# State-space stage: GpSimd multiplies two states at a time by C and takes a third B product; convolution, gate and state sums are reordered on TensorE

## The chip, the cores and the metric

One NeuronCore of a Trainium2 chip runs the whole program. The metric is device time in microseconds (us) from start to end of one execution. The engines are TensorE (PE in the profile; PEld is its weight load), VectorE (DVE), ScalarE (ACT), GpSimd (POOL) and SyncE (SP, which issues the DMAs). Each has its own instruction queue, works through it in order, and waits for the others on semaphores.

## What is computed

Two layers follow one another on an input of 8 images, 64 channels, 128x128. The first is an attention block on the image pooled to 64x64, followed by a bilinear upsampling. The second, which the change touches, is a state-space scan (Mamba) over all 131,072 tokens as one sequence, with 128 inner channels and 16 states for each channel:

```
xz = u @ in_proj_w.T
xh, z = xz[:, :d_inner], xz[:, d_inner:]
xc = silu(conv_b + sum_k shift(xh, k) * conv_w[:, k])      # 4 taps
dbc = xc @ x_proj_w.T                                      # dt (4), B (16), C (16)
delta = softplus(dt @ dt_proj_w.T + dt_proj_b)
A = -exp(A_log)
h_t = h_(t-1) * exp(delta_t * A) + (delta_t * xc_t) * B_t  # per channel and state
y_t = h_t @ C_t
y = (y + xc * D) * silu(z)
p = layernorm(y @ out_proj_w.T @ proj_w.T + proj_b)
out = silu(p) + u
```

## The kernel before, in words

`attention_phase` runs first and is not touched. `mamba_phase` then takes the tokens in 256 tiles of 512 (`TB`), 128 channels on the partitions. The four compute engines each run a loop over 8 images, 16 pairs of tiles (`PAIRS`) and the two tiles of a pair, written out as Python functions of a step number n, 0 to 15, one step for each state. Alongside step n of a tile every engine also does the part of the next tiles' preparation (`prep`) and of the last tile's ending (`post`) that is written for that n. The body of the loop goes from step 13 (`K`) of one tile to step 12 of the next. `prep(n - S)` with n from 13 to 15 is `prep` of -3, -2, -1.

For state n of tile g the work is this:

- TensorE spreads row n of B over the 128 partitions into one of four PSUM banks, `bbank[n % 4]` (`spread_b`, L1443). It does so three steps ahead (`AHEAD`) and must wait until the scan of state n-4 has freed the bank.
- VectorE multiplies that bank by `du` = delta * xc in place (L1198, one step ahead of its scan).
- ScalarE computes the decay exp(delta * A) into one of eight `da` buffers, four steps ahead (`LEAD`, L1343).
- VectorE scans: h = decay * h + input along the 512 tokens (`tensor_tensor_scan`, L1219), from the last column of the state's previous tile.
- GpSimd multiplies h by the row of C that a DMA has spread over the partitions (`cc`), into one of eight `pr` buffers (L1129).
- TensorE adds `pr` to `ybank` with an identity matrix (`add_state`, L1453), three steps later (`LAG`). Before state 0's sum it adds the skip xc * D (L1451), which waits for `yb` of the tile before.

Two states, 10 and 15 (`POOL_B`), take another way. Their rows of B come through the same DRAM buffer and DMA as C (rows S and following of `cc`), GpSimd multiplies them by `du` into `dbp` (L1118) at steps 2 and 10 of the same tile (`AT_STEP`), and since their bank is not used for B, ScalarE writes their decay into it (L1338), in its own step n. `FIRST_AT` and `DECAY_AT` count from `TURN`, ScalarE's order, how many decays must be done before a scan.

The rest of a tile: TensorE makes the upsampled tokens at step 13 (`prep(-3)`, L1395), ScalarE copies them out at step 15 (`prep(-1)`, L1256 to L1262). TensorE's convolution as two fp32 matmuls and the gate z of the tile before as a third stand in `prep(0)` (L1401 to L1406). ScalarE's Silu of both is in `prep(1)` (L1268, L1273), with the activation table's change on either side. TensorE's `prep(3)` makes delta's and B's and C's projections (L1409, L1411). ScalarE's `prep(4)` takes them from PSUM and runs the softplus chain (Abs, cast, Exp, copy of C to `ct`, two Identities, Ln; L1280 to L1297). GpSimd finishes it at steps 7 and 8 (L1090, L1095), VectorE makes delta (`dl`, L1177) after step 11, and GpSimd `du` after step 12 (L1099), which the next tile's first product waits for. `yb`, the gated y, is VectorE's after step 3 (L1184) and needs all 16 sums of its tile. GpSimd adds the residual after step 4 (L1111).

SyncE's queue: for each tile it waits for `ct`, writes it to DRAM, reads it back spread over 128 partitions in four DMAs of four rows and one with the B rows, loads the next tokens, waits for the residual and stores the output.

Of the kernel before, what the change touches and what calls it, by code (L numbers as in the profile page):

```python
# [18 lines left out]
ALU = mybir.AluOpType  # L19
# [859 lines left out]
K = 13  # L879
LEAD = 4  # L880
AHEAD = 3
LAG = 3


POOL_B = (10, 15)
AT_STEP = {2: 0, 10: 1}
NB = len(POOL_B)
OWN = [n for n in range(S) if n not in POOL_B]
TURN = [n if n in POOL_B else n - LEAD + 0.5 for n in range(S)]
FIRST_AT = [sum(max(0, 1 + math.floor((TURN[n] - other) / S)) for other in TURN) for n in range(S)]  # L890
DECAY_AT = [sum(1 + math.floor((TURN[n] - other) / S) for other in TURN) for n in range(S)]

# [1 line left out]
def mamba_phase(nc, zn, crow, small, sel, up, out):  # L894
# [5 lines left out]
    with ExitStack() as ctx:  # L900
# [53 lines left out]
        h = sb("h", [P, S, TB])  # L954
        da = sb("da", [P, 8, TB])
        cc = [sb(f"cc{i}", [P, S + NB, TB]) for i in range(2)]
        dbp = sb("dbp", [P, NB, TB])
        pr = sb("pr", [P, 8, TB])

        bbank = [psum(f"bbank{i}") for i in range(4)]  # L960
# [62 lines left out]
        @block.sync  # L1023
        def _(sp):
            sp.dma_start(wt[:, 0:P], small[:, 0:P]).then_inc(small_in, 16)
            sp.dma_start(wt[:, P:], small[:, P + skip:NCOL]).then_inc(small_in, 16)
            sp.dma_start(selb[:, :, :].rearrange("p n m -> p (n m)"), sel).then_inc(small_in, 16)

            def load(tau, t, par):
                for k in range(3):  # L1030
                    sp.dma_start(zw[par][:, k, :], zn[bass.ds(HEAD + tau * P + 64 * (k - 1), P), :])\
                      .then_inc(zw_in[par], 16)
                sp.dma_start(upw[par][:, :], up[bass.ds(t * P, P), :]).then_inc(zw_in[par], 16)

            def spread(tau, par, count, first):

                sp.wait_ge(ct_done, tau + 1)
                sp.dma_start(crow[par, :].rearrange("(n t) -> n t", t=TB), ct)\
                  .then_inc(c_out[par], 16)
                if not first:  # L1040
                    sp.wait_ge(prod_done, (tau - 1) * S)
                sp.wait_ge(c_out[par], count * 16)
                for k in range(4):
                    sp.dma_start(cc[par][:, 4 * k:4 * k + 4, :].rearrange("p n t -> p (n t)"),
                                 crow[par:par + 1, 4 * k * TB:(4 * k + 4) * TB].broadcast_to([P, 4 * TB]))\
                      .then_inc(c_in[par][k], 16)
                if not first:
                    sp.wait_ge(dbp_done, (tau - 1) * NB)
                sp.dma_start(cc[par][:, S:S + NB, :].rearrange("p n t -> p (n t)"),
                             crow[par:par + 1, S * TB:(S + NB) * TB].broadcast_to([P, NB * TB]))\  # L1050
                  .then_inc(b_in[par], 16)

            sp.sem_inc(out_dma[1], 16)
            load(0, 0, 0)
            load(1, 1, 1)
            for tau in (0, 1):
                spread(tau, tau, 1, True)
                sp.wait_ge(u_mm, tau + 1)
                load(tau + 2, tau + 2, tau)
            with sp.Fori(0, B) as b:  # L1060
                with sp.Fori(0, PAIRS) as i:
                    for s in range(2):
                        g = b * TPI + i * 2 + s
                        spread(g + 2, s, b * PAIRS + i + 2, False)

                        sp.wait_ge(u_mm, g + 3)
                        load(g + 4, i * 2 + s + 4, s)

                        sp.wait_ge(add_done, g + 2)
                        sp.dma_start(out[b, :, bass.ds((i * 2 + s) * TB, TB)], ot[s][:, :])\  # L1070
                          .then_inc(out_dma[s], 16)
            for s in range(2):
                sp.wait_ge(out_dma[s], 16 * (TILES // 2 + s))

            for s in range(2):
                sp.wait_ge(zw_in[s], 64 * (TILES // 2 + 2))
                for k in range(4):
                    sp.wait_ge(c_in[s][k], 16 * (TILES // 2 + 1))
                sp.wait_ge(b_in[s], 16 * (TILES // 2 + 1))

        @block.gpsimd
        def _(pool):
            def prep(n, tau, par):
                if n == 7:

                    pool.wait_ge(ev_done, tau + 1)
                    pool.wait_ge(ed_done, tau + 1)
                    pool.wait_ge(l2_done, tau)
                    pool.sem_inc(pool_passed, 1)
                    pool.tensor_tensor(cv[:, :], ed[:, :], ev[:, :], ALU.subtract).then_inc(cv_done, 1)  # L1090
                if n == 8:
                    pool.wait_ge(cv_done, tau + 1)
                    pool.wait_ge(lv_done, tau + 1)
                    pool.wait_ge(dl_done, tau)
                    pool.tensor_tensor(l2[:, :], lv[:, :], cv[:, :], ALU.subtract).then_inc(l2_done, 1)  # L1095
                if n == 12:
                    pool.wait_ge(dl_done, tau + 1)
                    pool.wait_ge(xc_done, tau + 1)
                    pool.tensor_tensor(du[par][:, :], dl[par][:, :], xc[par][:, :], ALU.mult).then_inc(du_done, 1)  # L1099

            def post(n, g, s, k):
                if n == 4:
                    residual(g, 1 - s, k)

            def residual(g, par, k):

                pool.wait_ge(so_done, g + 1)
                pool.wait_ge(ures_done, g)

                pool.wait_ge(out_dma[par], k * 16)  # L1110
                pool.tensor_tensor(ot[par][:, :], so[:, :], ures[par][:, :], ALU.add).then_inc(add_done, 1)  # L1111

            def inputs(k, g, par, count, first):

                pool.wait_ge(b_in[par], count * 16)
                if not first:
                    pool.wait_ge(scan_done, (g - 1) * S + POOL_B[k] + 1)
                pool.tensor_tensor(dbp[:, k, :], cc[par][:, S + k, :], du[par][:, :], ALU.mult).then_inc(dbp_done, 1)  # L1118

            def step(n, g, par, count, first):  # L1120
                c = g * S + n
                if n in AT_STEP:
                    inputs(AT_STEP[n], g, par, count, first)
                if n % 4 == 0:
                    pool.wait_ge(c_in[par][n // 4], count * 16)
                pool.wait_ge(scan_done, c + 1)
                if not first or n >= 8:
                    pool.wait_ge(sum_mm, c - 7)
                pool.tensor_tensor(pr[:, n % 8, :], h[:, n, :], cc[par][:, n, :], ALU.mult).then_inc(prod_done, 1)  # L1129

            for n in range(K):
                prep(n, 0, 0)
            for n in range(K):
                step(n, 0, 0, 1, True)
                prep(n, 1, 1)
            with pool.Fori(0, B) as b:
                with pool.Fori(0, PAIRS) as i:
                    for s in range(2):
                        g = b * TPI + i * 2 + s
                        for n in range(K, S):  # L1140
                            step(n, g, s, None, False)
                        for n in range(K):
                            step(n, g + 1, 1 - s, b * PAIRS + i + s + 1, False)
                            post(n, g, s, b * PAIRS + i)
                            prep(n, g + 2, s)
            residual(TILES, 1, TILES // 2)

        @block.vector
        def _(dve):
# [51 lines left out]
            def step(n, g, par, first):  # L1201
# [11 lines left out]

                    dve.wait_ge(prod_done, c - S + 1)
                if n in POOL_B:
                    decay, inp = bbank[n % 4][:, :], dbp[:, POOL_B.index(n), :]
                else:
                    decay, inp = da[:, n % 8, :], bbank[n % 4][:, :]
                dve.tensor_tensor_scan(h[:, n, :], decay, inp, h[:, n, TB - 1:TB],  # L1219
# [21 lines left out]
        def _(act):  # L1241
# [101 lines left out]
                act.activation(to, dl[par][:, :], ACT.Exp, scale=a[:, n:n + 1]).then_inc(da_done, 1)  # L1343

            def step(n, g, par, first):
                if n in POOL_B:
                    decay(n, g, par, first)
                if n + LEAD < S:
                    if n + LEAD not in POOL_B:
                        decay(n + LEAD, g, par, first)  # L1350
                else:
                    decay(n + LEAD - S, g + 1, 1 - par, False)
# [25 lines left out]
        def _(pe):  # L1378
# [8 lines left out]
            def prep(n, tau, par, count, start=False):  # L1387
                if n == -3:
# [6 lines left out]
                            mm = pe.matmul(ubank[64 * half:64 * half + 64, lo:hi], zw[par][:, k, :],  # L1395
                                           upw[par][:, lo:hi], start=True, stop=True)
                    mm.then_inc(u_mm, 1)
                if n == 0:
                    pe.wait_ge(u2_done, tau * 2 + 2)
                    pe.wait_ge(dl_done, tau)  # L1400
                    pe.matmul(vbank[:, :], tapw[:, 0, :], u2[par][:, 2:2 + TB], start=True, stop=False)  # L1401
# [54 lines left out]
            def step(n, g, par, first):  # L1456
# [2 lines left out]
                else:  # L1459
                    spread_b(n + AHEAD - S, g + 1, 1 - par, False)  # L1460

                if n >= LAG:
                    if n > LAG:
                        if n == LAG + 1:
                            add_state(0, g, par)
                        add_state(n - LAG, g)
                elif not first:
                    add_state(n - LAG + S, g - 1)

            for n in range(-3, K):  # L1470
                prep(n, 0, 0, 1, True)
# [123 lines left out]
```

## Time and profile before

| | |
|---|---|
| median of 3 runs | 11294.72 us (11294.07 to 11296.56) |
| profiled execution, its time | 11295.56 us |
| its span, first to last instruction | 11293.7 us |
| mean granted TensorE clock | 0.995 |
| busy over the span | PE 92%, DVE 85%, ACT 69%, POOL 71% |

The page cuts the span into 40 slices. GpSimd's are full from slice 13 on and DMA's at about four tenths: from there on, some 3,740 us into the span, it is the state-space stage. The shares over the whole span mix the two layers, so the change is to be read from that stage alone. Lengths of neighbouring instructions overlap a little on one engine, so what an instruction costs its engine is the distance from its start to the start of the next, not its length.

### The profile page before, as it was taken

The numbers are of one execution on the slowest core, as the hardware profiler recorded it, in microseconds if no ns is written. First come the engines' busy times: TensorE is split into PE (matmuls) and PEld (weight loads), VectorE is DVE, ScalarE is ACT, GpSimd is POOL, SyncE is SP. The second block draws the span as 40 slices with busy tenths as digits, with TensorE's granted clock in tenths as the row PEclk, the third lists the DMA queues.
The fourth block names the chain that finished last, engine by engine and source line by source line (L and its number), as shares of the span: only waits on it lengthen the run. The fifth ranks groups of instructions, "written<-read, shape, count | busy, mean of one in ns | idle before, by whom it ended". The sixth has DMA issues, their size and how long they took to land.

```text
span 11293.7 us, 162217 instructions
## 1 busy us (share of the span) xinstructions
PE 10443.9 (92%) x35555; PEld 3854.4 (34%) x35816; DVE 9586.9 (85%) x12534; ACT 7753.8 (69%) x12782; POOL 8018.2 (71%) x6496
## 2 busy tenths in 40 slices
PE   5999999999999899999999999999999999999998
PEld 2333333333333333333333333333333333333333
DVE  6555555555555799999999999999999999999999
ACT  2434444344343688888888888888888888888888
POOL 6143141340400699999999999999999999999999
PEclk9999999999999999999999999999999999999999
DMA  2011011010100344444444444444444444444444
GB/s 64 11 26 33 3 33 33 3 33 11 26 3 3 137 186 176 177 186 172 181 185 171 184 181 173 185 178 176 186 174 179 186 171 182 182 171 185 179 174 186
DMA packets 408766, 1435.32 MB, mean 127 GB/s; under 512 B 180387, under 2 KB 180515, under 8 KB 268199
## 3 DMA queue, kind: packets, MB, share of 16 engines
q1 hardware_dynamic: 408486, 1431.85, 34.0%
q8 instruction: 145, 2.38, 0.1%
q14 instruction: 135, 1.10, 0.0%
HBM read 1380.04 MB, written 51.62 MB: 127 GB/s over the span
## 4 chain that ended last, share of the span: by engine, by line
DVE 25%; issue 24%; PE 8%; ACT 5%; POOL 3%; DVEq 2%; POOLq 0%; ACTq 0%; DMA 0%; SPq 0%
DVE bbank L1198 12%; DVE h L1219 10%; POOL e L1095 3%; PE vbank L1402 2%; PE vbank L1401 2%; PE ybank L1453 2%; DVE qn L1188 2%; ACT L1276 1%; ACT sz L1273 1%; PE ubank L1405 1%; PE bbank L1443 1%; ACT da L1343 1%; ACT so L1311 1%; DVE dl L1177 1%; DVE yb L1184 1%
## 5 line engine op out<-in xcount | busy, mean ns | idle before, releaser
L1129 POOL TENSOR_TENSOR pr<-h,cc 128x512 f32<-128x512 f32 x4109 | 5154.4, 1270 | 543.0 <-DVE h L1219 542.2
L1219 DVE TENSOR_TENSOR_SCAN h<-da,h,bbank 128x512 f32<-128x512 f32 x3596 | 4502.1, 1263 | 0.0
L1453 PE MATMUL ybank<-pr,m_small 128*128 128x512 f32 x8212 | 4141.7, 595 | 0.6 <-POOL pr L1129 0.6
L1343 ACT ACTIVATE da<-dl,a 128x512 f32<-128x512 f32 x3599 | 2445.5, 713 | 148.6 <-DVE dl L1177 138.6
L368 DVE TENSOR_REDUCE mpart<-s 128x1 f32<-128x512 f32 x2048 | 1344.7, 685 | 1364.3 <-PE s L688 1357.7
L1198 DVE TENSOR_TENSOR bbank<-bbank,du 128x512 f32<-128x512 f32 x3597 | 2421.2, 673 | 4.4 <-POOL du L1099 2.4
L638 ACT ACTIVATE prob<-st 128x512 f32<-128x512 f32 x2048 | 1102.4, 595 | 1889.4 <-PE st L820 1855.9
L1443 PE MATMUL bbank<-bcs,selb 96*128 96x512 bf16 x3598 | 1387.4, 386 | 473.9 <-DVE h L1219 467.3
L1453 PEld LDWEIGHTS ybank<-pr,m_small 128*128 128x128 f32 x8212 | 1519.5, 191 | 830.0 <-POOL pr L1129 378.1
L297 POOL TENSOR_TENSOR qm<-qf,qh 128x512 bf16<-128x512 f32 x56 | 64.9, 1159 | 2044.4 <-ACT qh L613 2044.3
L1443 PEld LDWEIGHTS bbank<-bcs,selb 96*128 96x128 bf16 x3598 | 345.4, 96 | 2191.8 <-DVE h L1219 1790.0
L711 PE MATMUL ob<-prob,vv 128*64 128x512 f32 x4096 | 1039.4, 610 | 0.0
L820 PE MATMUL st<-qf,kt 64*128 64x512 f32 x3584 | 917.1, 590 | 0.0
L688 PE MATMUL s<-ka,qm 128*128 128x512 bf16 x2048 | 776.9, 379 | 41.4 <-issue 40.6
L687 PE MATMUL s<-ka,qh 128*128 128x512 bf16 x1787 | 688.0, 385 | 51.9 <-DVE mpart L368 51.5
L1219 DVE TENSOR_TENSOR_SCAN h<-bbank,h,dbp 128x512 f32<-128x512 f32 x513 | 652.6, 1272 | 56.7 <-ACT bbank L1343 56.7
L1090 POOL TENSOR_TENSOR ed<-ed,av 128x512 f32<-128x512 f32 x258 | 328.4, 1273 | 474.3 <-ACT ed L1295 474.3
L1268 ACT ACT_TABLE_LOAD x258 | 331.0, 1283 | 478.7 <-PE vbank L1402 476.4
L1118 POOL TENSOR_TENSOR dbp<-cc,du 128x512 f32<-128x512 f32 x514 | 653.1, 1271 | 4.4 <-DMA cc<-c_rows 4.4
L687 PEld LDWEIGHTS s<-ka,qh 128*128 128x128 bf16 x2048 | 197.4, 96 | 1058.4 <-DVE mpart L368 506.0
L816 PE MATMUL st<-mneg,erow 64*128 64x512 bf16 x2048 | 398.4, 385 | 33.3 <-DVE mneg L380 32.1
L820 PEld LDWEIGHTS st<-qf,kt 64*128 64x128 f32 x3584 | 346.4, 189 | 155.8 <-issue 132.7
(164 smaller groups left out, 12470.9 us busy)
## 6 DMA issues: line engine op xcount, KB each, us to landing
cc<-c_rows SPq DMA_DIRECT2D x1032, 1024.0 KB, 8.1
cc<-c_rows SPq DMA_DIRECT2D x258, 512.0 KB, 11.5
upw<-up SPq DMA_DIRECT2D x260, 256.0 KB, 10.3
xin<-x SPq DMA_DIRECT2D x128, 512.0 KB, 6.6
out<-ot SPq DMA_DIRECT2D x256, 128.0 KB, 2.3
zw<-zn_tokens SPq DMA_DIRECT2D x780, 32.0 KB, 10.5
c_rows<-crows SPq DMA_DIRECT2D x258, 36.0 KB
zn_tokens<-znb SPq DMA_DIRECT2D x64, 128.0 KB, 2.0
```

The lines of the kernel that those rows point to most:

```text
L368: dve.tensor_reduce(mpart[:, qb * 8 + kc:qb * 8 + kc + 1], s1[t % 2][:, :], AX.X, ALU.max).then_inc(s1_max, 1)
L638: act.activation(prob[t % 8][:, :], st[t % 4][:, :], ACT.Exp).then_inc(exp_done, 1)
L687: pe.matmul(s1[t % 2][:, :], qh[:, q], keys, start=True, stop=False)
L688: pe.matmul(s1[t % 2][:, :], qm[:, q], keys, start=False, stop=True).then_inc(s1_mm, 1)
L711: mm = pe.matmul(ob[64 * half:64 * half + 64, :], vv[p][:, k + half, C:2 * C], prob[(k + half) % 8][:, :], start=(k == 0), stop=(k == KT - 2))
L820: pe.matmul(banks[half][:, :], kt[p][lo:lo + 64, t * P:t * P + P], queries(p, j, lo, lo + 64), start=False, stop=True).then_inc(st_mm, 1)
L1129: pool.tensor_tensor(pr[:, n % 8, :], h[:, n, :], cc[par][:, n, :], ALU.mult).then_inc(prod_done, 1)
L1198: dve.tensor_tensor(bbank[n % 4][:, :], bbank[n % 4][:, :], du[par][:, :], ALU.mult)\
L1219: dve.tensor_tensor_scan(h[:, n, :], decay, inp, h[:, n, TB - 1:TB], ALU.mult, ALU.add).then_inc(scan_done, 1)
L1343: act.activation(to, dl[par][:, :], ACT.Exp, scale=a[:, n:n + 1]).then_inc(da_done, 1)
L1443: pe.matmul(bbank[n % 4][:, :], selb[:, n, :], bcs[par][:, :], start=True, stop=True)\
L1453: pe.matmul(ybank[:, :], w("ident"), pr[:, n % 8, :], start=False, stop=(n == S - 1))\
```

## The change

`POOL_B` becomes three states, 8, 12 and 15. Their B products are made by GpSimd at steps 0, 2 and 10, in place in `cc`, not in `dbp`, which goes away together with SyncE's wait for it. ScalarE makes these states' decays one step earlier. GpSimd's C products are made for two states at once, 128x1024, after the odd state's scan. TensorE adds two states at even steps, four and three steps behind, and its convolution and gate move from `prep(0)` to `prep(-1)`, step 15 of the tile ahead.

```diff
-LAG = 3
-POOL_B = (10, 15)
-AT_STEP = {2: 0, 10: 1}
+LAG = 4
+POOL_B = (8, 12, 15)
+AT_STEP = {0: 0, 2: 1, 10: 2}
 NB = len(POOL_B)
 OWN = [n for n in range(S) if n not in POOL_B]
-TURN = [n if n in POOL_B else n - LEAD + 0.5 for n in range(S)]
+TURN = [n - 1 if n in POOL_B else n - LEAD + 0.5 for n in range(S)]
...
-        dbp = sb("dbp", [P, NB, TB])
...
-                if not first:
-                    sp.wait_ge(dbp_done, (tau - 1) * NB)
                 sp.dma_start(cc[par][:, S:S + NB, :].rearrange("p n t -> p (n t)"),
...
                 pool.wait_ge(b_in[par], count * 16)
-                if not first:
-                    pool.wait_ge(scan_done, (g - 1) * S + POOL_B[k] + 1)
-                pool.tensor_tensor(dbp[:, k, :], cc[par][:, S + k, :], du[par][:, :], ALU.mult).then_inc(dbp_done, 1)
+                pool.wait_ge(du_done, g + 1)
+                pool.tensor_tensor(cc[par][:, S + k, :], cc[par][:, S + k, :], du[par][:, :],
+                                   ALU.mult).then_inc(dbp_done, 1)
...
-                if n % 4 == 0:
+                if n % 2 == 0:
+                    return
+                if n % 4 == 1:
                     pool.wait_ge(c_in[par][n // 4], count * 16)
                 pool.wait_ge(scan_done, c + 1)
                 if not first or n >= 8:
                     pool.wait_ge(sum_mm, c - 7)
-                pool.tensor_tensor(pr[:, n % 8, :], h[:, n, :], cc[par][:, n, :], ALU.mult).then_inc(prod_done, 1)
+                pair = slice((n - 1) % 8, (n - 1) % 8 + 2)
+                pool.tensor_tensor(pr[:, pair, :], h[:, n - 1:n + 1, :], cc[par][:, n - 1:n + 1, :], ALU.mult)\
+                    .then_inc(prod_done, 2)
...
-                    decay, inp = bbank[n % 4][:, :], dbp[:, POOL_B.index(n), :]
+                    decay, inp = bbank[n % 4][:, :], cc[par][:, S + POOL_B.index(n), :]
...
-                if n in POOL_B:
-                    decay(n, g, par, first)
+                if n + 1 in POOL_B:
+                    decay(n + 1, g, par, first)
...
-                if n == 0:
+                if n == -1:
                     pe.wait_ge(u2_done, tau * 2 + 2)
                     pe.wait_ge(dl_done, tau)
                     pe.matmul(vbank[:, :], tapw[:, 0, :], u2[par][:, 2:2 + TB], start=True, stop=False)
...
-                if n >= LAG:
-                    if n > LAG:
-                        if n == LAG + 1:
-                            add_state(0, g, par)
-                        add_state(n - LAG, g)
-                elif not first:
+                if n % 2 == 0 and n >= LAG:
+                    add_state(n - LAG, g, par)
+                    add_state(n - LAG + 1, g)
+                elif n % 2 == 0 and not first:
                     add_state(n - LAG + S, g - 1)
+                    add_state(n - LAG + S + 1, g - 1)
```

## Rows read from the trace of the kernel before

**Rows 1.** Busy us by engine (and instructions) in a stretch; columns: stretch, length, engines.
```profile
6000.00:7000.00 1000.00, 924.40 (x2595) 350.40 (x2594) 992.46 (x1127) 828.03 (x1334) 928.33 (x752) 1.00 0.46 179
```
**Rows 2.** Groups by line, same stretch: busy us, mean ns | idle before, releasers.
```profile
L1129 POOL TENSOR_TENSOR pr<-h,cc 128x512 f32<-128x512 f32 x547 | 686.1, 1270 | 72.6 <-DVE h L1219 72.6
...
L1198 DVE TENSOR_TENSOR bbank<-bbank,du 128x512 f32<-128x512 f32 x478 | 321.7, 673 | 0.0
```
**Rows 3.** One line, whole span: min/median/max ns, first and last start us.
```profile
L1184 DVE TENSOR_TENSOR yb<-ybank,sz x256: 653/660/669, 3800.0 to 11269.1; 128x512 f32<-128x512 f32 x128
```
**Rows 4.** The page's costliest groups, whole span, columns as in rows 2.
```profile
L1219 DVE TENSOR_TENSOR_SCAN h<-bbank,h,dbp 128x512 f32<-128x512 f32 x513 | 652.6, 1272 | 56.7 <-ACT bbank L1343 56.7
```
**Rows 5.** Timeline, VectorE: start us, length us, instruction, count, [idle before <-releaser].
```profile
6014.66 2.43 DVE L1219 TENSOR_TENSOR_SCAN h<-da,h,bbank 128x512 f32<-128x512 f32 x2
...
6017.68 1.27 DVE L1219 TENSOR_TENSOR_SCAN h<-bbank,h,dbp 128x512 f32<-128x512 f32 x1
6018.87 0.67 DVE L1198 TENSOR_TENSOR bbank<-bbank,du 128x512 f32<-128x512 f32 x1
6019.45 1.27 DVE L1219 TENSOR_TENSOR_SCAN h<-da,h,bbank 128x512 f32<-128x512 f32 x1
...
6034.21 2.44 DVE L1219 TENSOR_TENSOR_SCAN h<-da,h,bbank 128x512 f32<-128x512 f32 x2
...
6037.68 1.28 DVE L1219 TENSOR_TENSOR_SCAN h<-bbank,h,dbp 128x512 f32<-128x512 f32 x1 [0.44 <-ACT bbank L1343]
```
**Rows 6.** Timeline, GpSimd.
```profile
6012.10 3.72 POOL L1129 TENSOR_TENSOR pr<-h,cc 128x512 f32<-128x512 f32 x3
...
6017.01 3.72 POOL L1129 TENSOR_TENSOR pr<-h,cc 128x512 f32<-128x512 f32 x3
```
**Rows 7.** One tile's instructions, attention layer, GpSimd's 128x1024; columns as rows 3.
```profile
L247 POOL TENSOR_TENSOR rowsum<-xin x56: 2339/2347/2621, 166.4 to 2874.0; 128x1024 f32<-128x1024 f32 x56
...
L281 POOL TENSOR_TENSOR rowsum<-xin x8: 2337/2440/2635, 18.9 to 81.0; 128x1024 f32<-128x1024 f32 x8
```
**Rows 8.** Timeline, TensorE: spread, state sum, convolution, gate, spread.
```profile
6015.98 0.39 PE L1443 MATMUL bbank<-bcs,selb 96*128 96x512 bf16 x1 [0.16 <-DVE h L1219]
6016.20 1.02 PE L1453 MATMUL ybank<-pr,m_small 128*128 128x512 f32 x2
...
6020.10 1.02 PE L1401 MATMUL vbank<-u,tapw 128*128 128x512 f32 x2
6020.96 1.02 PE L1402 MATMUL vbank<-u,tapw 128*128 128x512 f32 x2
6021.91 1.12 PE L1405 MATMUL ubank<-u,m_small 64*128 64x512 f32 x2
6022.96 0.39 PE L1443 MATMUL bbank<-bcs,selb 96*128 96x512 bf16 x1
```
**Rows 9.** Timeline, ScalarE, in two neighbouring tiles.
```profile
6016.47 0.58 ACT L1262 COPY u<-ubank 64x512 f32<-64x512 f32 x1
...
6022.13 1.28 ACT L1268 ACT_TABLE_LOAD   x1 [3.72 <-PE vbank L1402]
...
6026.61 1.95 ACT L1343 ACTIVATE da<-dl,a 128x512 f32<-128x512 f32 x3
...
6036.88 0.68 ACT L1343 ACTIVATE bbank<-dl,a 128x512 f32<-128x512 f32 x1
...
6057.61 0.56 ACT L1284 CAST bcs<-ubank 96x512 bf16<-96x512 f32 x1
...
6061.25 0.71 ACT L1343 ACTIVATE da<-dl,a 128x512 f32<-128x512 f32 x1
...
6062.57 0.71 ACT L1343 ACTIVATE da<-dl,a 128x512 f32<-128x512 f32 x1
```
**Rows 10.** DMA, 6000 to 6100 us in 40 slices: busy tenths, GB/s.
```profile
DMA  0279999400000589999000002399999000002799
GB/s 0 67 242 410 423 423 397 137 0 0 0 0 7 110 347 416 423 419 364 13 0 0 0 0 48 71 393 423 423 421 320 0 0 0 0 0 67 236 410 426
```

More of the change, by code:

```diff
@@ L1140, in _ @@
                         for n in range(K, S):
-                            step(n, g, s, None, False)
+                            step(n, g, s, b * PAIRS + i + 1, False)
                         for n in range(K):
```

## Prediction

> **What bounds the kernel now.** I read the busy time by stretch first, then the groups by line, then the timelines of two neighbouring tiles. In 1000 us of the state-space stage VectorE is busy 992.46, GpSimd 928.33, TensorE 924.40, ScalarE 828.03 [rows 1]. VectorE is the bound, and GpSimd and TensorE stand 7% behind it, so little can be handed to them. A tile takes (11269.1 - 3800.0) / 255 = 29.29 us, from `yb` to `yb` [rows 3]. In it GpSimd works 0.92833 x 29.29 = 27.2 and TensorE 27.1. GpSimd's C products wait only for scans and VectorE's B products for nothing [rows 2]. VectorE's one regular wait is for a decay that ScalarE writes into a bank: 56.7 us in all [rows 4], or 0.22 per tile, taken as 0.44 in every second tile, at state 10 [rows 5]. So the floor of a tile is what VectorE issues, and the change is worth what it takes off that, as long as no other queue becomes late.
>
> **The B product taken off VectorE.** From scan to scan without a product is 1.19 us (6017.68 to 6018.87), and a product adds 6018.87 to 6019.45 = 0.58 [rows 5]. One product fewer: -0.58 per tile. Its mean length, 0.673 [rows 2], overlaps its neighbours and would count too much.
>
> **The decays one step earlier.** The wait for state 10's decay goes, -0.22 per tile, if the new ones come in time. What is late next is state 8: ScalarE reaches its decay after state 10's, behind the softplus chain, and VectorE reaches scan 8 after a step without a product. That is the tightest place, so I time it from the start of scan 14, the last release in this loop.
>
> On VectorE, two scans of 2.43 with the last 1.26 long put scan 14 at 6015.83 and scan 15 at 6017.68, 1.85 later; from there to scan 8 (6034.21) are 16.53, less the 0.58 removed: 17.80 [rows 5].
>
> On TensorE the spread of state 1 follows scan 14's start by 6015.98 - 6015.83 = 0.15. A spread takes 0.22 (6015.98 to 6016.20), an fp32 matmul pair 0.86 (6020.10 to 6020.96), the second convolution matmul ahead of the gate 0.95, the gate 1.05 [rows 8]. In the new order come: spread 0.22, sums 10 and 11 1.72, spread 0.22, convolution 1.81, gate 1.05, spread 0.22, sums 12 and 13 1.72, two spreads 0.44, sums 14 and 15 1.72, spread 0.22, delta's projection 0.86, and B's and C's, which ends 1.02 after its start. With the 0.15 this makes 11.37. It is queue order, not waits: each scan named in it ends earlier than that.
>
> On ScalarE the cast starts some 0.04 later (an estimate: Silu follows the same kind of matmul so), decay 9 comes 6061.25 - 6057.61 = 3.64 behind it, the slot after the Relu another 1.32, and a further decay (1.95 - 0.71) / 2 = 0.62; state 8's lasts 0.68 and the scan started 6037.68 - 6037.56 = 0.12 after such a decay ended [rows 5, 9]. Sum 11.37 + 0.04 + 3.64 + 1.32 + 0.62 + 0.68 + 0.12 = 17.79, against VectorE's 17.80: a tie. With some twenty terms rounded to 0.01 to 0.05 and the order in a queue never quite as drawn, I give it -0.4 to +0.55, and take a stall of 0.05 per tile, nearest to the rows.
>
> ScalarE itself isn't late there although one tile in two changes its table only after the convolution (1.28) [rows 9]: Silu, gate, Silu, table and two decays, not three as before, end about 10.0 after scan 14, half a us ahead of delta's projection (10.5). That is what the earlier convolution buys. The new place also makes each bank decay wait for a scan one nearer (state 8's for scan 4), which ended over 4 us before ScalarE gets there, so nothing behind it is held. Its own wait, for the token copies, is covered: they end at 6016.47 + 0.58 = 6017.05, 1.22 after scan 14 [rows 9], and nothing between `dl` and scan 14 changes for them, while TensorE wants them at 0.15 + 0.22 + 1.72 + 0.22 = 2.31. Without that cover, all TensorE work behind it, the spread of state 3 first, would move by the lateness less 1.1.
>
> **GpSimd.** Four instructions lie between 6012.10 and 6017.01, so one costs 1.227 [rows 6]. Before, 22 per tile (16 C, 2 B, 4 others) make 27.0, near the 27.2 above. After, 7 single ones make 8.59, and 8 pairs come. No row shows this pair. The nearest are the pooling sums of 128x1024, two full fp32 operands: 2.34 at best, 2.44 and 2.35 in the median, 2.635 at worst [rows 7]; less the 0.04 of overlap, 2.30 to 2.59. Without any saving it is 2 x 1.227 = 2.45. I take 2.30, the 56-fold median, because GpSimd's length in this stage hardly varies beside VectorE (mean 1.270) [rows 2]. Then 8 x 2.30 + 8.59 = 27.0, and 28.2 at 2.45, under the 28.5 that VectorE needs. The pairing pays for the added product, but at 2.45 just so.
>
> Inside the tile the longest queue is pair 6-7, `cv`, `l2`, pair 8-9, B of 15, pair 10-11, `du`: released by scan 7, it takes 3 x 2.30 + 4 x 1.227 + 0.1 = 11.9, and VectorE's next product wants `du` 12.45 after scan 7 (scans 8 to 14 with five products, and `dl` and `qn` at an estimated 0.6 each, a product's length less the overlap: 7 x 1.19 + 5 x 0.58 + 1.2). Cover 0.5 at 2.30, 0.1 at 2.45, and 0.3 per tile lost at 2.59. `l2` is ready 1.7 ahead of `dl`. B of 8 and 12 are done 3.6 and 7.1 after scan 15, long before their scans at 14.7 and 21.8. A pair starts only after the odd state's scan; behind it in the queue stand the single instructions just timed, and TensorE's sums wait for it (below).
>
> **TensorE.** It loses one spread (0.22) of 27.1. The sums wait for pairs: pair 10-11 ends 10.65 after scan 7 ends, sum 10 is wanted at 11.6; pair 14-15 ends 2.4 after scan 15 and its sums are wanted 4.5 after; pair 8-9 ends late enough to hold TensorE for about 1 us, but at step 12, ahead of a wait for scan 12 that is there anyway. Behind each such wait stand the next spreads, with VectorE behind them. Moving convolution and gate evens this: the spread of state 4 now comes behind 2.9 us of them, and in the new order ends 0.8 ahead of its product; `yb` has its last sum 0.6 ahead. So: no cost, from 0 to +0.2.
>
> **DMA.** One more row adds 256 KB per tile. Transfers run some 17 of 29 us and end near 6018.9, at 423 GB/s while they run [rows 10], so 0.6 us more. The B rows come last and are wanted at step 0, about 2.4 after scan 15's end (6018.9), not at step 2. With a tile 0.75 shorter about 1 us of cover is left, and the copy to `ct` is some 0.9 earlier. No cost; without cover GpSimd waits, and it has 1.3 free in a tile. SyncE's dropped wait was met already by its wait for the C products. The in-place write and the wait for `du`, GpSimd's own of steps before, cost nothing.
>
> **Sum.** 0.58 x 256 = 148 and 56.7 together are 205, less 0.05 x 256 = 13: 192. The profiled execution took 11295.56 (span 11293.7 and 1.9 around it; 0.8 above the median): 11295.56 - 192 = 11103.
>
> **A rule against it.** GpSimd pays 1.227 where VectorE pays 0.58 [rows 5, 6], so a product moved costs twice what it saves unless the pairs pay for it or time is idle. The Trainium skill, GPSIMD Engine Reference, section Engine selection, says to keep elementwise work on VectorE, as GpSimd is about 2x slower with two inputs. The trace agrees on the ratio, 2.1, but 7% of GpSimd is free [rows 1]. If none of it could be used and the pairs saved nothing, the move would cost 1.227 - 0.58 = 0.65 per tile, and the time would be 11295.56 + 0.65 x 256 = 11462: the far end of rival 2.
>
> **Rivals.**
> 1. State 8's decay binds. ScalarE would come 0.2 to 0.55 late in each tile: 11090 + 256 x 0.2 to 0.55 = 11141 to 11231. For it: the tie above, and the same kind of wait in the trace now. Against: ScalarE's slack ahead of the projection.
> 2. GpSimd becomes the bound, and the kernel slower. It decides where a pair costs (29.29 - 8.59) / 8 = 2.59 or more; at 2.65 the tile is 29.8 and the time about 11424 (up to 11462, above). For it: the worst sum of rows 7 lies exactly there. Against: medians of 2.35 and 2.44, and a steady 1.27 here.
> 3. The product goes and its time doesn't: TensorE's queue, in order behind pairs or the moved convolution, takes the 0.58 back, and only part of the 0.22 is won: 11235 to 11300. For it: 94% busy after the change. Against: the covers of 0.6 to 1.1 above.
>
> **How the numbers follow.** Forecast (stall 0 to 0.2, 11078 to 11141): 0.58. Rival 1: 0.22. Rival 3: 0.12, of which 0.05 within 0.2% (22 us, about what a measurement of this kernel tells from no change). Rival 2: 0.08, slower. Faster 0.87, same 0.05, slower 0.08. The range covers forecast and rival 1: 11075 to 11230.
>
> **What would show it.** After, a tile of about 28.55 from `yb` to `yb`; 13 B products per tile on VectorE; pairs 2.3 to 2.35 long; VectorE busy 99%, and its idle time, if any, before scan 8 with ScalarE's bank decay as releaser (rival 1), before the first B product with `du` (rival 2), or before B products with TensorE's spread (rival 3). ScalarE's wait for the convolution, up to 3.72 now, shrinks by some 2. I am wrong if the pair takes more than 2.45, or if VectorE waits in more than one place.

## The result and the profile after

The changed kernel takes 11115.4 us (11112.59 to 11117.08, 4 runs) beside 11295.64 of the kernel before, a ratio of 0.9839 with a 95% interval of 0.9825 to 0.9854. The forecast was 11103, with a range of 11075 to 11230. The profiled execution took 11117.08, its span 11115.4.

Busy time by stretch, columns as in [rows 1]:

```profile
6000.00:7000.00 1000.00, 925.63 (x2626) 361.11 (x2627) 996.68 (x1121) 853.53 (x1365) 956.16 (x526) 1.00 0.50 193
```

The line of the gated y, columns as in [rows 3]:

```profile
L1185 DVE TENSOR_TENSOR yb<-ybank,sz x256: 653/656/692, 3805.3 to 11091.2; 128x512 f32<-128x512 f32 x128
```

The page's costliest groups that answer to [rows 2, 4]:

```profile
L1129 POOL TENSOR_TENSOR pr<-h,cc 128x1024 f32<-128x1024 f32 x2054 | 4843.2, 2358 | 300.4 <-DVE h L1220 151.7
...
L1199 DVE TENSOR_TENSOR bbank<-bbank,du 128x512 f32<-128x512 f32 x3340 | 2240.1, 671 | 7.5 <-PE bbank L1444 4.5
...
L1220 DVE TENSOR_TENSOR_SCAN h<-bbank,h,cc 128x512 f32<-128x512 f32 x770 | 980.8, 1274 | 26.3 <-ACT bbank L1344 2.1
```

From one gated y to the next, a tile now takes (11091.2 - 3805.3) / 255 = 28.572 us, against 29.291 [rows 3]: 0.719 less, 184 us over 256 tiles. The first tile's gated y comes 5.3 us later than before, so the profiled executions differ by less, 178.5. VectorE is busy 996.68 of 1000, up from 992.46 [rows 1], with 3340 products in place of 3597. GpSimd's pair takes 2.358 us. TensorE is busy 925.63, nearly as before (924.40).

The timelines of VectorE, ScalarE, TensorE and GpSimd in one tile, start and length in us, the wait before in brackets:

```profile
6010.49 2.43 DVE L1220 TENSOR_TENSOR_SCAN h<-da,h,bbank 128x512 f32<-128x512 f32 x2
6012.85 0.66 DVE L1199 TENSOR_TENSOR bbank<-bbank,du 128x512 f32<-128x512 f32 x1
6013.61 1.28 DVE L1220 TENSOR_TENSOR_SCAN h<-bbank,h,cc 128x512 f32<-128x512 f32 x1
...
6023.13 2.44 DVE L1220 TENSOR_TENSOR_SCAN h<-da,h,bbank 128x512 f32<-128x512 f32 x2
6025.49 0.67 DVE L1199 TENSOR_TENSOR bbank<-bbank,du 128x512 f32<-128x512 f32 x1
6026.08 1.27 DVE L1220 TENSOR_TENSOR_SCAN h<-bbank,h,cc 128x512 f32<-128x512 f32 x1
```

```profile
6000.08 1.28 ACT L1269 ACT_TABLE_LOAD   x1 [1.79 <-PE vbank L1403]
...
6007.22 0.58 ACT L1285 CAST bcs<-ubank 96x512 bf16<-96x512 f32 x1 [0.25 <-PE ubank L1412]
...
6010.88 0.71 ACT L1344 ACTIVATE da<-dl,a 128x512 f32<-128x512 f32 x1
...
6012.81 0.68 ACT L1344 ACTIVATE bbank<-dl,a 128x512 f32<-128x512 f32 x1
```

```profile
6006.09 1.02 PE L1412 MATMUL ubank<-xc,m_small 128*128 128x512 f32 x2
...
6020.37 1.98 PE L1454 MATMUL ybank<-pr,m_small 128*128 128x512 f32 x4 [1.26 <-POOL pr L1129]
...
6024.46 0.39 PE L1444 MATMUL bbank<-bcs,selb 96*128 96x512 bf16 x1 [0.87 <-DVE h L1220]
```

```profile
6023.81 1.28 POOL L1096 TENSOR_TENSOR du<-dl,xc 128x512 f32<-128x512 f32 x1
```

The product at 6012.85 should be followed by scan 8 0.58 later, at 6013.43; it starts at 6013.61, 0.12 after state 8's decay ends on ScalarE (6012.81 + 0.68). VectorE loses 0.18 there in each tile, and from starts it is the only place in the stage where it regularly waits. VectorE's wait lists show nothing of it, and its group on the page shows only 26.3 us for the whole span (0.10 per tile), since the product before is listed as busy until 6013.51. So the wait is read from starts.

So the theory: a tile is the larger of what VectorE issues (28.57 - 0.18 = 28.39) and the queue from scan 14 through TensorE and ScalarE to state 8's decay (28.57). The rivals: TensorE's sums of pairs set it (the chain that ended last is 40% TensorE), GpSimd sets it, or the product alone makes the gain and the new order nothing.

### The profile page after: what moved, and what is told of

It reads as the page before. It is cut to its first block, busy times and chain, and to the rows that moved or that the text cites. A ratio compares the mean times of both kernels' runs of the same rounds, so it can differ in the third digit from the quotient of the medians.

```text
span 11115.4 us, 157096 instructions
## 1 busy us (share of the span) xinstructions
PE 10334.1 (93%) x35559; PEld 3868.1 (35%) x35559; DVE 9431.7 (85%) x12277; ACT 7792.9 (70%) x12782; POOL 8055.7 (72%) x4698
## 4 chain that ended last, share of the span: by engine, by line
PE 40%; issue 12%; DVE 8%; POOL 6%; DVEq 1%; POOLq 0%; ACT 0%; DMA 0%; SPq 0%; ACTq 0%
PE ybank L1454 20%; PE bbank L1444 5%; DVE h L1220 3%; POOL e L1092 3%; POOL ed L1087 3%; PE ubank L1406 2%; PE pbank L1428 2%; DVE bbank L1199 2%; PE vbank L1402 2%; PE vbank L1410 2%; PE ubank L1412 2%; PE vbank L1403 2%; PE ybank L1452 2%; DVE qn L1189 2%; DVE dl L1178 1%
## 5 line engine op out<-in xcount | busy, mean ns | idle before, releaser
L1129 POOL TENSOR_TENSOR pr<-h,cc 128x1024 f32<-128x1024 f32 x2054 | 4843.2, 2358 | 300.4 <-DVE h L1220 151.7
L1454 PE MATMUL ybank<-pr,m_small 128*128 128x512 f32 x8212 | 3889.3, 595 | 326.0 <-POOL pr L1129 326.0
L1220 DVE TENSOR_TENSOR_SCAN h<-da,h,bbank 128x512 f32<-128x512 f32 x3339 | 4147.6, 1260 | 0.0
L1344 ACT ACTIVATE da<-dl,a 128x512 f32<-128x512 f32 x3342 | 2284.8, 713 | 239.3 <-DVE dl L1178 229.4
L1199 DVE TENSOR_TENSOR bbank<-bbank,du 128x512 f32<-128x512 f32 x3340 | 2240.1, 671 | 7.5 <-PE bbank L1444 4.5
L1444 PE MATMUL bbank<-bcs,selb 96*128 96x512 bf16 x3341 | 1200.2, 384 | 224.2 <-DVE h L1220 223.5
L1220 DVE TENSOR_TENSOR_SCAN h<-bbank,h,cc 128x512 f32<-128x512 f32 x770 | 980.8, 1274 | 26.3 <-ACT bbank L1344 2.1
L1114 POOL TENSOR_TENSOR cc<-cc,du 128x512 f32<-128x512 f32 x771 | 982.0, 1274 | 12.6 <-DMA cc<-c_rows 12.6
L687 PE MATMUL s<-ka,qh 128*128 128x512 bf16 x2048 | 791.0, 386 | 47.6 <-DVE mpart L368 46.9
L1344 ACT ACTIVATE bbank<-dl,a 128x512 f32<-128x512 f32 x770 | 521.2, 677 | 0.0
```

What stands on the lines that cost most here:

```text
L687: pe.matmul(s1[t % 2][:, :], qh[:, q], keys, start=True, stop=False)
L1114: pool.tensor_tensor(cc[par][:, S + k, :], cc[par][:, S + k, :], du[par][:, :], ALU.mult).then_inc(dbp_done, 1)
L1129: pool.tensor_tensor(pr[:, pair, :], h[:, n - 1:n + 1, :], cc[par][:, n - 1:n + 1, :], ALU.mult)\
L1199: dve.tensor_tensor(bbank[n % 4][:, :], bbank[n % 4][:, :], du[par][:, :], ALU.mult)\
L1444: pe.matmul(bbank[n % 4][:, :], selb[:, n, :], bcs[par][:, :], start=True, stop=True)\
L1454: pe.matmul(ybank[:, :], w("ident"), pr[:, n % 8, :], start=False, stop=(n == S - 1))\
```

## The experiments

Differences in us are against the kernel before on the same chip; the changed kernel's is -180. The kernel before took 11291.67 beside the runs on state 8's decay, two B products, convolution at step 0 and single products, and 11299.43 beside the other four, so differences between the two groups are known to some 8 us.

**State 8's decay a step earlier** (of the changed kernel):

```diff
+BEFORE = {n: 2 if n == 8 else 1 for n in POOL_B}
-TURN = [n - 1 if n in POOL_B else n - LEAD + 0.5 for n in range(S)]
+TURN = [n - BEFORE[n] if n in POOL_B else n - LEAD + 0.5 for n in range(S)]
...
-                if n + 1 in POOL_B:
-                    decay(n + 1, g, par, first)
+                for m in POOL_B:
+                    if n == m - BEFORE[m]:
+                        decay(m, g, par, first)
```

> The changed kernel with one thing moved: ScalarE makes state 8's decay at its step 6, ahead of state 10's, not at step 7 behind it. Theory (a tile is the larger of what VectorE issues, 28.39 us, and the queue from scan 14 through TensorE and ScalarE to state 8's decay, 28.57): the 0.18 us ahead of scan 8 goes, no other wait comes, 28.39 per tile, about 11070 us. Rival (TensorE's sums of pairs set the tile, as the chain of the profiled execution is 40% TensorE): the wait turns up at another place on VectorE, 28.57 and 11115 us stay.

11063.07 us (11061.7 to 11064.07), a ratio of 0.9797 (0.978 to 0.9813), 229 less. Busy time by stretch, then the gated y's line:

```profile
6000.00:7000.00 1000.00, 931.78 (x2651) 363.69 (x2650) 1000.00 (x1129) 858.65 (x1376) 961.39 (x530) 1.00 0.50 196
```

```profile
L1186 DVE TENSOR_TENSOR yb<-ybank,sz x256: 651/652/665, 3799.9 to 11035.2; 128x512 f32<-128x512 f32 x128
```

VectorE is busy throughout, and a tile is (11035.2 - 3799.9) / 255 = 28.374. Moving one ScalarE instruction past another gave 0.198 per tile, so state 8's decay was what bound the changed kernel. TensorE's sums did not. This version is faster than both kernels.

**Two B products, the rest as changed** (`POOL_B = (10, 15)`, `AT_STEP = {2: 0, 10: 1}`):

> The changed kernel with two B products on GpSimd, states 10 and 15 at steps 2 and 10 as before; pairs, order and the earlier decays stay. Theory (VectorE's issue): one more product of 0.60 on VectorE and no wait for a decay: 28.99 per tile, about 11225 us. Rival (pairs and order on TensorE carry the gain): 28.6, about 11120 us.

11211.82 us (11211.0 to 11217.12), ratio 0.9929, -80. The gated y's line:

```profile
L1185 DVE TENSOR_TENSOR yb<-ybank,sz x256: 651/652/692, 3799.6 to 11186.1; 128x512 f32<-128x512 f32 x128
```

28.967 per tile, VectorE busy throughout. The third product is therefore worth 28.967 - 28.374 = 0.593 per tile, 152 us in all; pairs, order and earlier decays without it give 29.291 - 28.967 = 0.324.

**Only the decays, in the kernel before** (the new `TURN` and `decay(n + 1)` alone):

> The kernel before with one part of the change alone: the decays of states 10 and 15, which go into a PSUM bank, one step earlier in ScalarE's order. Theory (the wait of VectorE ahead of scan 10 is a term of its own): it goes, 29.00 us per tile in place of 29.29, about 11222 us. Rival (ScalarE is late in every second tile whatever its order): the wait stays or moves to another scan, 11280 to 11295 us.

11255.76 us (11251.84 to 11260.31), ratio 0.996 (0.9946 to 0.9975), -44: between the two. VectorE's timeline around the next tile's first product, and GpSimd's `du` ahead of it:

```profile
6058.73 2.44 DVE L1219 TENSOR_TENSOR_SCAN h<-da,h,bbank 128x512 f32<-128x512 f32 x2
6061.19 0.70 DVE L1198 TENSOR_TENSOR bbank<-bbank,du 128x512 f32<-128x512 f32 x1
...
6087.82 2.44 DVE L1219 TENSOR_TENSOR_SCAN h<-da,h,bbank 128x512 f32<-128x512 f32 x2
6090.35 0.70 DVE L1198 TENSOR_TENSOR bbank<-bbank,du 128x512 f32<-128x512 f32 x1
```

```profile
6059.87 1.29 POOL L1099 TENSOR_TENSOR du<-dl,xc 128x512 f32<-128x512 f32 x1
```

The wait ahead of scan 10 is gone. But a product follows two scans by 2.36 where nothing waits (6010.49 to 6012.85 above); here it is 2.46, and 2.53 in the next tile (6087.82 to 6090.35), 0.10 and 0.17 late, as `du` ends at 6061.16. That is 0.14 per tile, 35 us, and with it the 74 expected become 39, near the 44 measured. GpSimd's queue in front of `du` stood right behind the wait that went.

**Convolution and gate back at step 0** (`n == 0` in TensorE's `prep`):

> The changed kernel with TensorE's convolution and gate back at step 0. Theory (the queue to state 8's decay): the convolution then starts behind the spread of state 3, which waits for scan 15, and sums 12 and 13, some 2.8 us later; Silu, the table and two decays on ScalarE pass that on, and scan 8 waits 1 to 2.2 us more per tile: 29.6 to 30.6 per tile, 11380 to 11640 us, slower than the kernel before. Rival (the move only evens out TensorE, which has 7% free): 28.6 to 28.7, 11115 to 11150 us.

11663.68 us (11660.24 to 11667.2), ratio 1.0327 (1.031 to 1.0344), +372. VectorE's scan 8 and ScalarE's table load ahead of Silu:

```profile
6028.57 1.28 DVE L1220 TENSOR_TENSOR_SCAN h<-bbank,h,cc 128x512 f32<-128x512 f32 x1 [1.69 <-ACT bbank L1344]
```

```profile
6015.91 1.28 ACT L1269 ACT_TABLE_LOAD   x1 [4.51 <-PE vbank L1403]
```

The wait for state 8's decay is there, 1.69 us. The theory's range (11380 to 11640) was just short. It had not reckoned with TensorE's clock: the mean granted clock is 0.982 in this run, against 0.994 to 0.995 in the profiles of before and after, and the trace has 87 falls of it in the state-space stage, for a few us each. Right behind them stand VectorE's other listed waits, for the spreads of B, 85 times and 74.5 us in all.

**The third product with the old order** (C products and sums one by one, `LAG = 3`, convolution at 0):

> The changed kernel with only the third B product and the earlier decays: C products one by one, sums one by one three steps behind, convolution and gate at step 0, all as before. Theory (without the order on TensorE the decay of state 8 comes late): convolution 6.15 us after scan 14, ScalarE's cast 1.3 us later in tiles that change the table behind it, VectorE waits 0.3 to 1.3 us ahead of scan 8: 28.7 to 29.6 per tile, 11150 to 11390 us. Rival (the product alone makes the gain, the order only follows it): 28.4 to 28.6, 11070 to 11120 us.

11374.46 us (11368.1 to 11380.57), ratio 1.0067 (1.005 to 1.0083), +75: taking a product off VectorE makes the kernel slower if the order stays. VectorE and ScalarE:

```profile
6026.00 0.68 DVE L1195 TENSOR_TENSOR bbank<-bbank,du 128x512 f32<-128x512 f32 x1
6027.77 1.28 DVE L1216 TENSOR_TENSOR_SCAN h<-bbank,h,cc 128x512 f32<-128x512 f32 x1 [1.09 <-POOL pr L1126]
```

```profile
6026.97 0.68 ACT L1340 ACTIVATE bbank<-dl,a 128x512 f32<-128x512 f32 x1
```

The page names GpSimd as releaser, but scan 8 starts 0.12 after the decay's end (6027.65), as it does in the other kernels. GpSimd's product of this state that the scan needs is that of the tile before, long done. So the decay is what it waited for: 1.19 from starts (6026.00 + 0.58 to 6027.77), and 28.374 + 1.19 is about the tile that this kernel takes, 29.57.

**C products one by one, the rest as changed**:

```diff
-                if n % 2 == 0:
-                    return
-                if n % 4 == 1:
+                if n % 4 == 0:
...
-                pool.tensor_tensor(pr[:, pair, :], h[:, n - 1:n + 1, :], cc[par][:, n - 1:n + 1, :], ALU.mult)\
-                    .then_inc(prod_done, 2)
+                pool.tensor_tensor(pr[:, n % 8, :], h[:, n, :], cc[par][:, n, :], ALU.mult).then_inc(prod_done, 1)
```

> The changed kernel with GpSimd's 16 C products one by one, 128x512, as before; the rest, TensorE's sums two at a time too, stays. Theory (GpSimd is not the bound): 23 x 1.227 = 28.2 us of 28.57, with du ready just about when VectorE wants it: 28.57 to 28.75, 11115 to 11165 us. Rival (the pairs are what makes room for the third product): GpSimd's queue in front of du is late, VectorE waits before the next tile's first product, over 28.9 and over 11200 us.

11241.61 us (11233.55 to 11266.05), ratio 0.9952 (0.9935 to 0.9969), -50. The theory falls here. Busy time by stretch of 5 us (the third number from the right is the granted clock of TensorE as a share of its full speed), then TensorE and VectorE:

```profile
6090.00:6095.00 5.00, 4.11 (x10) 1.54 (x10) 5.00 (x6) 3.88 (x7) 5.00 (x5) 1.00 0.97 401
6095.00:6100.00 5.00, 3.68 (x17) 1.96 (x18) 4.66 (x7) 4.90 (x10) 5.00 (x5) 0.75 0.99 417
```

```profile
6095.31 0.39 PE L1440 MATMUL bbank<-bcs,selb 96*128 96x512 bf16 x1 [1.20 <-DVE h L1216]
...
6097.73 0.61 PE L1440 MATMUL bbank<-bcs,selb 96*128 96x512 bf16 x1 [1.01 <-DVE h L1216]
6098.13 3.26 PE L1450 MATMUL ybank<-pr,m_small 128*128 128x512 f32 x4
```

```profile
6099.18 0.70 DVE L1195 TENSOR_TENSOR bbank<-bbank,du 128x512 f32<-128x512 f32 x1 [0.34 <-POOL du L1096]
...
6117.02 1.28 DVE L1216 TENSOR_TENSOR_SCAN h<-bbank,h,cc 128x512 f32<-128x512 f32 x1 [0.64 <-ACT bbank L1340]
```

Two things stand here. `du` is late, 0.27 to 0.4. And behind two waits of 1.20 and 1.01, with only the small upsampling matmuls between them, TensorE's granted clock falls for some us: the two sums take 3.26 where they take 1.88, the lower of its two levels (1.2 in place of 2.4 GHz), everything behind them comes late, and scan 8 waits 0.64. In the state-space stage of this trace the clock falls 83 times, about once in three tiles, and all 83 waits of scan 8 over 0.15 us stand in the same tile behind such a fall. The profiles of the kernels before and after and of the other experiments so far, convolution at step 0 apart, have no fall in the stage.

**The same with TensorE's wait filled:**

```diff
-for k, lo, hi in ((0, 0, P), (1, P, 3 * P), (2, 3 * P, 4 * P)):
+for k, lo, hi in ((0, 0, P), (0, 0, P), (2, 3 * P, 4 * P), (1, P, 3 * P), (2, 3 * P, 4 * P)):
```

> The changed kernel with C products one by one, and four of TensorE's six upsampling matmuls made twice at step 13 (the same result again), which fills most of its wait of 0.95 us ahead of the spread at step 14. Theory (the single products cost 0.45 us per tile because TensorE's two waits of 1.2 and 1.0 us now stand close together and its granted clock falls to half behind them in one tile of four): clock 0.995 in place of 0.982, about 11130 to 11170 us, faster with more work. Rival (GpSimd's queue in front of du is the cause, the clock a consequence): 11240 us or more, with the waits for du as before.

11180.35 us (11174.09 to 11182.98), ratio 0.9892 (0.9876 to 0.9909), -119; the theory's range ended 10 us below. The core's span and mean granted clock, TensorE's timeline, VectorE's:

```profile
core 0: 11177.7 us, clock 0.997
```

```profile
6041.19 1.53 PE L1392 MATMUL ubank<-upw,zw 128*64 128x128 f32 x20
6043.19 0.39 PE L1440 MATMUL bbank<-bcs,selb 96*128 96x512 bf16 x1 [0.47 <-DVE h L1216]
```

```profile
6041.86 2.45 DVE L1216 TENSOR_TENSOR_SCAN h<-da,h,bbank 128x512 f32<-128x512 f32 x2
6044.58 0.70 DVE L1195 TENSOR_TENSOR bbank<-bbank,du 128x512 f32<-128x512 f32 x1 [0.27 <-POOL du L1096]
```

With eight more matmul records (x20, not x12) the second wait is 0.47, the clock stays up (0.997 against 0.982, and no fall in the stage), and the kernel is 69 us faster with more to do (61 between the times as they are). What is left against the changed kernel, 61 us or 0.24 per tile, is `du`: its product is late in every tile, here by 0.36 (6044.58 less 6041.86 is 2.72, not 2.36), 0.41 in the mean, while the 0.18 ahead of scan 8 is gone. So both readings hold, each for about half of the 130 us: the single products make `du` late, and with them TensorE's waits stand so that the clock falls. The changed kernel, with pairs, shows neither.

**One GpSimd product more** (the first experiment's kernel; at step 6 a product of `du` and `xc` that nobody reads):

> The changed kernel with state 8's decay at ScalarE's step 6, and one further GpSimd product of 128x512 per tile, at step 6, which nobody reads. Theory (GpSimd is 1.1 us short of the bound): 27.1 + 1.23 = 28.3 of VectorE's 28.39, but its queue from scan 7 to du has only 0.4 us to spare: 0.1 to 0.3 us per tile, 11090 to 11140 us. Rival (room is what the busy share says, 4%): 11063 us as without it. Second rival (GpSimd at its limit upsets TensorE's clock): over 11150 us with a granted clock under 0.99.

11267.63 us (11264.69 to 11274.82), ratio 0.9971 (0.996 to 0.9983), -32: 197 more than without it, for an instruction of 1.23 us on an engine with 1.1 us free. By stretch, TensorE, VectorE:

```profile
6010.00:6015.00 5.00, 4.55 (x15) 1.86 (x17) 4.77 (x5) 3.47 (x8) 5.00 (x4) 0.66 1.01 424
```

```profile
6010.45 3.68 PE L1462 MATMUL ybank<-pr,m_small 128*128 128x512 f32 x4 [2.20 <-POOL pr L1136]
...
6039.96 1.98 PE L1462 MATMUL ybank<-pr,m_small 128*128 128x512 f32 x4 [1.44 <-POOL pr L1136]
...
6068.95 1.98 PE L1462 MATMUL ybank<-pr,m_small 128*128 128x512 f32 x4 [2.20 <-POOL pr L1136]
```

```profile
6012.33 2.45 DVE L1227 TENSOR_TENSOR_SCAN h<-da,h,bbank 128x512 f32<-128x512 f32 x2
6015.19 0.70 DVE L1206 TENSOR_TENSOR bbank<-bbank,du 128x512 f32<-128x512 f32 x1 [0.42 <-POOL du L1100]
```

The product that needs `du` is some 0.5 late in every tile (here 6015.19 less 6012.33 is 2.86, not 2.36), which makes about 136 of the 197 us: the theory had the place, but at 0.1 to 0.3 per tile not the size. TensorE waits up to 2.20 for the pair 8-9. Behind such a wait the two sums took 3.68 at a granted clock of 0.66, but 1.98 behind one of 1.44 and behind another of 2.20, as they do at full clock. Up to 11000 us the clock fell behind 104 of 141 waits of 2.2, and behind none of 103 of 1.4. So a wait of 2.2 makes the fall likely, not certain. By its signs (over 11150 us, clock 0.978) the second rival came true, but what it can explain is the smaller part.

## Why the prediction was right, point by point

- **The product off VectorE.** 0.58 forecast, 0.593 measured (two B products against three). Right; the distance between starts was the measure to take, the mean length of 0.671 would have promised 20 us more.
- **The decays.** 0.22 forecast, taken from the idle time that the page lists. What went, with the pairs and the new order, is 0.324: that wait and what lay near it. The listed 0.44 in every second tile is 0.53 if read from starts: scan 10 came at 6037.68 where two scans and a product let it at 6037.15. Half of that, 0.27, is the wait. `du` adds some hundredths: in one tile of [rows 5] a product follows two scans by 2.41 (6014.66 to 6017.07), not 2.36. About 0.03 isn't traced. A term that was sized too small by reading a wait from brackets.
- **State 8's decay.** Forecast as a tie, 17.79 against 17.80, and a stall of 0.05. In the profile after, scan 14 starts at 6024.30 (6023.13 + 2.44 - 1.27), less a tile of 28.57 at 5995.73, so 17.88 pass to scan 8 (6013.61), and VectorE would have needed 17.70: a stall of 0.18, and 0.198 by the experiment. The place was right; the size lies in the forecast's bounds, at the edge towards rival 1. The queue was 0.09 longer than the sum, 0.07 of it because ScalarE's cast starts 0.11 behind the projection's end (6006.09 + 1.02 to 6007.22) and not the estimated 0.04. VectorE was 0.10 shorter, 0.07 of it because scan 15 now follows scan 14 by 1.78 (6024.30 to 6026.08): the 1.85 of the sum came from a tile in which `du` was late.
- **Sum.** -0.593 - 0.324 + 0.198 = -0.719 per tile (steps from kernel to kernel, so they must add up to what was measured), against -0.75 forecast: one gain and one stall, both sized too small, nearly cancelled, and that the time came so close is in part luck. Two figures of the prediction don't follow from their terms, and nothing hangs on them: without a stall the time is 11295.56 - 205 = 11090, not 11078, and 7 x 1.19 + 5 x 0.58 + 1.2 is 12.43, not 12.45.
- **GpSimd.** A pair was put at 2.30 of the engine's time, from the 128x1024 sums of the attention layer [rows 7]; it takes 2.358, and 2.31 from start to start (5998.90 to 6001.21 on its timeline). Rival 2 did not come, and its point, 2.59, was far. But "pairing pays for the added product, but at 2.45 just so" was wrong in what follows from it: at 2 x 1.227 the single products cost 130 us (-50 against -180). The forecast gave a cover of 0.1 there and left out that singles also change where TensorE waits. With pairs the cover forecast was 0.5; `du` ends 0.40 ahead of its product (6023.81 + 1.28 to 6025.49).
- **TensorE.** "No cost" held. Its wait for pair 8-9 was forecast at about 1 us and is 1.26; ScalarE's wait for the convolution fell to 1.79 in both tiles, from 3.72 and 2.2. That the convolution's move is needed was read rightly, though no price was put on it: without it the kernel stands at +372, not -180.
- **DMA.** The B rows came in time in the changed kernel: GpSimd's wait for them is 12.6 us in the whole span and none of it in the steady part.
- **The rule.** The advice of the Trainium skill (GPSIMD Engine Reference, section Engine selection) to keep elementwise work on VectorE was outweighed, though less by idle time than by the pairs: GpSimd is busy 27.32 us per tile (0.95616 x 28.572), beside 27.19 before (0.92833 x 29.291). How little room there is shows in the last experiment: one further product on GpSimd, which takes nothing off VectorE, and of 229 us gained 32 are left.

What stays open: why ScalarE's table load now stands behind the wait in both tiles of a pair, where before it stood ahead of it in one; why the clock fell behind one wait of 2.20 and not behind the other; and some 0.03 per tile of the 0.324.

## What to carry to other kernels

Work taken off the bounding engine is worth its start-to-start distance, but only as long as the queues of the others, walked instruction by instruction from the last release to the next, end before it: here two of them (state 8's decay, `du`) stood within 0.5 us of VectorE, and the same product gave -180, -50 or +75 us depending on how the work on the other engines was paired and ordered. Where such a walk ends in a tie, move the late instruction one place up in its queue in the same change: here it gave another 48 us for nothing. And read short waits from starts, not from the idle column. The Trainium skill (Perfetto Trace Analysis, section GPSIMD Engine Instruction) says to time GpSimd's instructions by the spacing of their starts and not by their spans. The trace agrees there (1.270 long, 1.227 from start to start), and VectorE's waits needed it too: 0.18 us per tile, of which the lists show 0.10 at most.

## What the runs showed of the hardware

- TensorE's waits have a price beyond their length. With single products its waits are nearly the same in sum (1.20 and 1.01, against 1.26 and 0.87 us per tile), but closer together, and the granted clock fell to the lower level behind them 83 times in 256 tiles, never in the changed kernel's stage. Filling one with matmuls that compute the same thing again ended the falls and made the kernel 69 us faster.
- GpSimd's 128x1024 product is 2.358 long against 2 x 1.270, 0.18 less. From start to start pairing saves 2 x 1.227 - 2.31 = 0.144 each time, 1.15 us per tile for the 8 pairs, which is nearly the whole of the added product (1.227).
